# Softmax maximum and exponential of the router logits: once per half of a group instead of once per group

**Profiler page.** The page is one execution under the profiler, slowest core; times in us unless marked ns, Lnnn a source line. Parts: engine busy times, 40 slices in busy tenths (PEclk is TensorE's granted clock), DMA queues, the critical chain, the costliest instruction groups (busy, mean ns, idle before and its releaser), DMA issues. The chain is left out here.

```text
span 2547.2 us, 31842 instructions
## 1 busy us (share of the span) xinstructions
PE 2480.6 (97%) x11384; PEld 1852.8 (73%) x11384; DVE 1280.6 (50%) x2347; ACT 720.0 (28%) x1147; POOL 809.1 (32%) x830
## 2 busy tenths in 40 slices
PE   7999999999999999999998999999999999999997
PEld 5454555454545454677888889899999899999987
DVE  2244654636546455555434454464544555545554
ACT  0211221122221222322213333343433434334333
POOL 1211122203131303120033444454544545345343
PEclk9999999999999999999999999999999999999999
DMA  4101010111111111122355555565555656455453
GB/s 162 48 25 50 25 67 17 42 42 48 36 33 50 42 42 66 67 100 94 121 159 153 180 175 182 157 191 167 187 160 165 199 172 196 145 171 187 150 176 110
DMA packets 141616, 290.58 MB, mean 114 GB/s; under 512 B 25574, under 2 KB 33766, under 8 KB 140512
## 3 DMA queue, kind: packets, MB, share of 16 engines
q1 hardware_dynamic: 97216, 181.91, 22.0%
q0 software_dynamic: 44320, 107.64, 13.4%
HBM read 233.54 MB, written 77.10 MB: 122 GB/s over the span
## 5 line engine op out<-in xcount | busy, mean ns | idle before, releaser
L59 PE MATMUL ps_exp<-xeT_hi,ew_hi 128*128 x1472 | 495.9, 337 | 0.0
L61 PE MATMUL ps_exp<-xeT_hi,ew_lo 128*128 x1472 | 485.7, 330 | 0.0
L60 PE MATMUL ps_exp<-xeT_lo,ew_hi 128*128 x1472 | 485.1, 330 | 0.0
L1460 POOL DMA_INDIRECT out<-yo,slots x160 | 220.1, 1376 | 277.9 <-DVE yo L1611 242.6
L61 PEld LDWEIGHTS ps_exp<-xeT_hi,ew_lo 128*128 128x128 f32 x1472 | 276.9, 188 | 10.1
L60 PEld LDWEIGHTS ps_exp<-xeT_lo,ew_hi 128*128 128x128 f32 x1472 | 277.6, 189 | 9.1
L59 PEld LDWEIGHTS ps_exp<-xeT_hi,ew_hi 128*128 128x128 f32 x1472 | 277.2, 188 | 8.9
L1594 DVE TENSOR_TENSOR gate_e<-ps_exp,sil_e 128x320 f32<-128x320 f32 (+3 forms) x184 | 99.3, 539 | 326.1 <-ACT sil_e L1560 326.1
L950 PE MATMUL ps_att<-V,probsT 128*128 128x512 f32 x544 | 248.7, 597 | 5.8 <-ACT probsT L1037 5.2
L312 POOL DMA_INDIRECT xe<-xn,slots x165 | 161.4, 978 | 268.3 <-PE ps_exp L1470 194.6
L931 PE MATMUL ps_att<-xnT,QM 128*128 128x512 f32 (+3 forms) x640 | 244.6, 529 | 0.0
(11 more groups left out here) (192 smaller groups left out, 3699.8 us busy)
## 6 DMA issues: line engine op xcount, KB each, us to landing
w_raw<-in_L_ffn_w SPq DMA_DIRECT2D x98, 1024.0 KB, 5.4
XN<-in_x SPq DMA_DIRECT2D x8, 1024.0 KB, 5.7
T<-in_x SPq DMA_DIRECT2D x16, 512.0 KB, 3.6
x<-A SPq DMA_DIRECT2D x16, 512.0 KB, 2.8
xn<-H SPq DMA_DIRECT2D x16, 512.0 KB, 2.9
xn2T<-T SPq DMA_DIRECT2D x16, 512.0 KB, 3.2
xT<-xn2T SPq DMA_DIRECT2D x8, 1024.0 KB, 10.5
x1t<-x SPq DMA_DIRECT2D x8, 1024.0 KB, 6.3
```

The costliest lines, as they stand in the source:

```text
L59: pe.matmul(out, lhsT[0], rhs[0], start=start, stop=False)
L60: pe.matmul(out, lhsT[0], rhs[1], start=False, stop=False)
L61: return pe.matmul(out, lhsT[1], rhs[0], start=False, stop=stop)
L1460: pool.indirect_dma_start(out=out, out_offset=bass.IndirectOffsetOnAxis(ap=slots[:, e, t, 0:1], axis=0), in_=yo[:, t, :], in_offset=None, ...
```

**Timings so far.**

- median of 3 runs: 2545.91 us (2545.13 to 2547.14)
- profiled execution, its own time: 2548.89 us
- its span in the trace: 2547.2 us
- PE busy: 2480.6 us (97%)
- DVE busy: 1280.6 us (50%)
- ACT busy: 720.0 us (28%)
- POOL busy: 809.1 us (32%)
- mean granted TensorE clock: 0.991

**Computes.**

```python
def _gate(xf, wg):
    logits = xf @ wg.T                       # 32 experts
    scores = jax.nn.softmax(logits, axis=-1)
    sg = scores.reshape(-1, G, E // G)
    group_scores = sg.max(axis=-1)
    _, gtop = jax.lax.top_k(group_scores, LG)
    keep_g = jnp.sum(jax.nn.one_hot(gtop, G, dtype=jnp.float32), axis=1) > 0
    masked = jnp.where(keep_g[:, :, None], sg, -jnp.inf).reshape(-1, E)
    _, idx = jax.lax.top_k(masked, K)
    w = jnp.take_along_axis(scores, idx, axis=1)
    w = w / (w.sum(-1, keepdims=True) + 1e-09) * ROUTE_SCALE
    return (w.astype(xf.dtype), idx)

x = x + xattn(layernorm(x), ctx)             # self-attention, cross-attention, W1, norms
x = x + ffn(layernorm(x))                    # shared expert + routed experts
```

**Patch.** The step `lmax` (row maximum of the logits on DVE, exponential with its sum on ACT) leaves the chain of the whole group and becomes the last step of each half's chain: two reductions of 128x2x32 instead of one of 128x4x32, and the two exponentials of a half behind its own maximum. The semaphores `logits_made`, `lmax_ready` and `lexped` become one per half. The first transpose of a half waits for the exponential of that half of the group before instead of for that of the whole group; half 1 still waits for the ranks. The new `lmax` of group g waits in the list for `groups` of group g-1, which reads the same tiles. With these rules the list of tokens is placed anew.

```diff
@@ HALF_STEPS, GROUP_STEPS
-    ("turn3b", "pe", 0.45, 0.7), ("logits", "pe", 1.8, 0)]
+    ("turn3b", "pe", 0.45, 0.7), ("logits", "pe", 1.8, 0), ("lmax", "dve", 0.5, 0.7)]
 GROUP_STEPS = [
-    ("lmax", "dve", 0.5, 1.2), ("groups", "dve", 2.5, 0), ("keep", "dve", 2.0, 0), ("choose", "dve", 2.5, 0),
+    ("groups", "dve", 2.5, 0), ("keep", "dve", 2.0, 0), ("choose", "dve", 2.5, 0),
@@ token_places
             if g:
-                needs.append(("logits", g - 1, h))
+                needs.append(("lmax", g - 1, h))
         if i == 0 and h == 2:
-            needs += [("logits", g, 0), ("logits", g, 1)]
+            needs += [("lmax", g, 0), ("lmax", g, 1)]
             if g:
                 needs.append(("slots", g - 1, 2))
-        if name == "turn1a" and g:
-            needs.append(("lmax", g - 1, 2))
-            if h == 1:
-                needs.append(("place", g - 1, 2))
+        if name == "turn1a" and g and h == 1:
+            needs.append(("place", g - 1, 2))
+        if name == "lmax" and g:
+            needs.append(("groups", g - 1, 2))
@@ TensorE
                     if n == 0 and i == 0 and g:
-                        pe.wait_ge(s["lexped"], g)
+                        pe.wait_ge(s["lexped"][h], g)
                         if h:
                             pe.wait_ge(s["ranks_read"], g)
...
-                    mm.then_inc(s["logits_made"], 1)
+                    mm.then_inc(s["logits_made"][h], 1)
@@ ScalarE
                 elif name == "lmax":
-                    act.wait_ge(s["lmax_ready"], g + 1)
-                    for t in range(GT):
-                        last = act.activation(m["lexp"][:, t, :], ps[:, TK + t // 2, t % 2 * E:(t % 2 + 1) * E], ACT.Exp,
+                    act.wait_ge(s["lmax_ready"][h], g + 1)
+                    for i in range(2):
+                        t = 2 * h + i
+                        last = act.activation(m["lexp"][:, t, :], bank[:, i * E:(i + 1) * E], ACT.Exp,
                                               bias=m["lmax"][:, t:t + 1], scale=1.0,
                                               accum_out=m["lsum"][:, t:t + 1])
-                    last.then_inc(s["lexped"], 1)
+                    last.then_inc(s["lexped"][h], 1)
@@ VectorE
                 elif name == "lmax":
-                    dve.wait_ge(s["logits_made"], 2 * g + 2)
-                    lg = ps[:, TK:TK + 2, 0:2 * E].rearrange("p u (t e) -> p u t e", e=E)
-                    link(dve.tensor_reduce(m["lmax"][:].rearrange("p (u t) -> p u t", u=2), lg, AX.X, ALU.max))
-                    dve.tensor_scalar(m["lmax"][:], m["lmax"][:], -1.0, None, ALU.mult).then_inc(s["lmax_ready"], 1)
+                    dve.wait_ge(s["logits_made"][h], g + 1)
+                    link(dve.tensor_reduce(m["lmax"][:, half], bank[:, 0:2 * E].rearrange("p (t e) -> p t e", e=E),
+                                           AX.X, ALU.max))
+                    dve.tensor_scalar(m["lmax"][:, half], m["lmax"][:, half], -1.0, None, ALU.mult
+                                      ).then_inc(s["lmax_ready"][h], 1)
                 elif name == "groups":
-                    dve.wait_ge(s["lexped"], g + 1)
+                    both(dve, "lexped", g + 1)
```

More of the change, by code:

```diff
@@ L750, in attend_and_tokens @@
                  "q_made q_copied v_made v_copied scored max_linked max_ready exped p_turned p_copied pv_used "
-                 "rinv_ready a_ready linked stats_made eps_added logits_made "
-                 "lmax_ready lexped hot_made counted tri_zero tri_made iotas_made "
+                 "rinv_ready a_ready linked stats_made eps_added "
+                 "hot_made counted tri_zero tri_made iotas_made "
                  "bits_made ranks_read slots_ready scattered").split()
         half_names = ("var_ready rstd_ready h_ready turned T_copied cscored cmax_ready cexped cturned cp_copied c_made "
-                      "c_copied f_made f_copied x1_ready xn2_ready x1_stored xn_stored xnT_stored x_again").split()
+                      "c_copied f_made f_copied x1_ready xn2_ready logits_made lmax_ready lexped x1_stored xn_stored xnT_stored x_again").split()
         s = {n: sem(n + "_a") for n in names}
```

**Forecast.** TensorE was taken to bound the time; added DVE and ACT work summed to 0 on its path, and one gap filled net gave 2545.9 - 3 = 2543 us. The range was 2535 to 2552 us.

**Effect.** About level: a run takes 0.27% less time than it did.

The kernel after takes 2539.31 us (median of 16 runs, 2537.22 to 2543.05); the kernel before took 2546.68 us in the runs beside it (16 runs, 2541.48 to 2551.36). The ratio is 0.9973 with a 95% interval of 0.9966 to 0.9981: 0.27% faster, some 7 us. The range of the prediction holds it; the likeliest case, no change beyond 0.2%, was not what happened, and the gain is more than twice the 3 us that were forecast. So the two traces differ by 10.5 us of span, some 3 us more than the medians.

The account below looks back on a forecast made before the run.

Parts of the forecast that it names:

- the likeliest case: Whole kernel: time within 0.2% of the kernel before, chance 0.49; faster by over 0.2% had 0.33, slower 0.18.
- the 3 us that were forecast: Attention list: one gap of TensorE filled net, about 3 us less, from 2545.9 to 2543 us.
- TensorE bounds the stage: Where the change acts: TensorE busy nearly without a break, no wait of its first 1100 us for the exponential of the logits.
- the split semaphore: Semaphore of the logits: costs TensorE nothing by itself, its wait already moved away by the transpose's place in the list.
- the added work of DVE: DVE: eight added reductions and scalings, at most 3.7 us, on a half idle engine; 0 on the path.
- loads of the Exp table: ACT, between the shared expert's Silus: Exp table loads are added, off the path, costing 0 there.
- only the new list can move the time: Attention steps: added work sums to 0 on the path; half 0's transposes land elsewhere, so the list can move.
- the end of the routing moves little: Routing: half 1 still waits for the ranks, so its end moves little; no size given.
- a gap between the transposes of x and the first q: Attention groups: a token landing between x and q fills such a gap, worth 2.0 to 3.8 us.
- the 28 us that the prediction counted as open to another placement: TensorE stalls: 12.1 us before first q, 6.3 and 5.2 for copies of probabilities, 4.0 before W1.
- The price of slow clock behind a wait: TensorE: eight matmuls behind a 2.02 us gap took 5.40 us against 3.60; 1.8 us of clock per stall.
- the new list could have been worse: Desynchronised halves: two stalls behind unready DVE or ACT steps, 8.6 us more net, 2554 us; slower had chance 0.18.

**Why the gain came, and why it was forecast too small.**

**The main cause.** The kernel after is 0.27% faster because its tokens stand at new places in the list, under which TensorE spends less time at half speed: over all executions on record 6.0 of the 6.8 us by which the mean time fell are granted clock, and only 0.8 us is anything else (table below). The new list happens to avoid two places where TensorE waited long, 3.25 us at 678 us and 3.97 us at 1017 us, together 7.2 us, with about 4 us of half-speed clock right behind them; nearly all of these 7.2 us came back in smaller waits, the clock did not. It is not that a bank, or a semaphore, is free earlier. With the maximum and exponential of each half and a semaphore for each half, but the old list, the kernel took 2547.1 us, a ratio of 1.0 (0.999 to 1.0009) to the kernel before. With none of the change, but the two steps that blocked DVE and ACT at these places moved by one and two attention steps, it took 2534.0 us, 12.5 us less than before and 5 us less than with the change. This shows what the two places cost in the old list. That their absence is what the new list gained by is argued from it, and is not the whole story: another list for the kernel with the change had no wait of 3 us either and took 2545.2 us.

**How the two waits arose.** Each engine takes its instructions in order, so a token that waits on another engine holds up all that stands behind it. The timeline of the kernel before, around the first place (start us, us, instruction, idle before and who ended it):

```profile
670.80 2.46 DVE L334 BATCH_NORM_STATS2 x_stats<-XN 128x6 f32<-128x512 f32 x4
...
674.28 1.04 DVE L1278 TENSOR_REDUCE kept<-zero 128x128 f32<-128x512 f32 x1
...
676.06 0.42 DVE L1186 TENSOR_REDUCE cmax<-ps_att 128x2 f32<-128x256 f32 x1
...
676.72 0.37 ACT L1078 ACTIVATE T<-ps_att,cmax 128x128 f32<-128x128 f32 x1 [4.71 <-DVE cmax L1188]
...
677.42 0.37 ACT L1037 COPY probsT<-ps_att 128x256 f32<-128x256 f32 x1
...
677.85 2.93 PE L950 MATMUL ps_att<-V,probsT 128*128 128x512 f32 x3 [3.25 <-ACT probsT L1037]
```

DVE had the statistics of the next x and a router step ahead of the maximum of the cross scores; ACT stood 4.71 us before the exponential that needs this maximum, and behind that exponential stood the copy of the probabilities that TensorE needed. The input of that copy had been transposed at 670.78 us. With the exponential one attention step later in the list ACT made the copy first:

```profile
671.45 0.19 ACT L1060 ACTIVATION_READ_ACCUMULATOR probs<-ps_att,nmax 128x1 f32 x1
671.55 0.36 ACT L1040 COPY probsT<-ps_att 128x256 f32<-128x256 f32 x1
676.36 0.37 ACT L1081 ACTIVATE T<-ps_att,cmax 128x128 f32<-128x128 f32 x1 [4.45 <-DVE cmax L1192]
```

ACT still waits there, 4.45 us, but nobody waits for it. This move was worth 5.8 us (2539.8 us with the other move alone, 2534.0 us with both).

At the second place the blocked engine was DVE, behind a high part that ACT made from a load from DRAM. ACT, the kernel before:

```profile
1012.13 1.90 ACT L452 CAST x_hi_s<-xT 128x2048 fp32r<-128x2048 f32 x1 [4.34 <-DMA xT<-xn2T]
```

DVE and PE, the kernel before:

```profile
1014.06 2.29 DVE L456 TENSOR_TENSOR x_lo_s<-xT,x_hi_s 128x2048 fp32r<-128x2048 f32 x1 [3.87 <-ACT x_hi_s L452]
1016.27 0.68 DVE L1204 TENSOR_TENSOR A<-ps_att,b_sb 128x512 f32<-128x512 f32 x1
...
1017.10 6.21 PE L998 MATMUL ps_att<-W_sb,T 128*128 128x512 f32 x8 [3.97 <-DVE A L1204]
```

The first x of the shared expert arrived at 1012 us, its high part was made, then its low part, and only then did DVE empty the bank in which TensorE wanted to put the next product of W1. In the kernel after these W1 steps stand one attention step later, and TensorE does not wait for DVE there:

```profile
1011.47 3.70 PE L998 MATMUL ps_att<-W_sb,T 128*128 128x512 f32 x8 [0.42 <-ACT T L1072]
...
1020.55 3.60 PE L998 MATMUL ps_att<-W_sb,T 128*128 128x512 f32 x8
```

With the split of x alone moved two attention steps back in the kernel before, the time fell by 6.7 us. With the W1 steps moved instead, the wait went to the next token that needs DVE and was 6.06 us long. The Trainium skill, "Perfetto Trace Analysis", section "Sequencer Loop", describes a sequencer that reads one instruction after the other, with the instruction waiting for its semaphores; the traces agree, with 3.87 us of DVE idle while the bank of W1 stood full.

**The clock behind the waits.** Windows of 10 us of the kernel before, at the two places (us, busy time of PE, PEld, DVE, ACT and POOL, granted clock as a part of full speed, DMA share, GB/s):

```profile
676.00:686.00 10.00, 8.15 (x23) 4.28 (x24) 4.91 (x24) 1.39 (x6) 0.00 (x0) 0.83 0.00 0
...
1015.00:1025.00 10.00, 7.90 (x18) 3.85 (x19) 5.23 (x8) 0.97 (x2) 0.00 (x0) 0.66 0.31 116
```

Right behind the 3.97 us wait the eight matmuls of W1 took 6.21 us where 3.60 us is usual. The missing clock from 100 to 1040 us, as the sum over windows of 10 us of (1 - granted clock) x 10 us, is 10.2 us in the kernel before and 1.8 us in the kernel after. This is why PE's busy time fell by 8.1 us with the same matmuls: most of the difference between the two traces is clock, a small part waits (in the first 1100 us the waits behind attention steps fell from 14.1 + 6.3 + 5.2 + 4.0 + 1.2 + 0.2 = 31.0 us to 15.7 + 8.3 + 2.5 + 1.8 + 0.7 + 0.4 = 29.4 us). The Trainium skill, "TensorE: Matmul & The Clock Gate", section "What's actually happening", gives two levels of this clock, 1.2 and 2.4 GHz; the trace agrees, since the same 128x512 matmul of the q products took 592 ns in the median and 1222 ns at the longest.

The same holds over all executions, not only the profiled ones. Each run has its span and its mean granted clock; the missing clock of a run is (1 - clock) x span. The clock is on record to 0.001, so a single execution can be off by 1.3 us, a mean over ten or more by a few tenths, and the mean over four by somewhat more. The placing model's number in the last two rows is the delay between engines with which the tokens are placed, 0.7 instead of 0.8 us; it only makes another list. Means, in us:

| kernel | executions | time | missing clock | time less missing clock |
|---|---|---|---|---|
| before | 31 | 2546.3 | 20.4 | 2525.9 |
| after | 16 | 2539.5 | 14.4 | 2525.1 |
| the change's instructions on the old list | 10 | 2546.4 | 20.6 | 2525.8 |
| before, split of the first x two steps later | 9 | 2539.4 | 17.2 | 2522.2 |
| before, both blocking steps moved | 4 | 2534.0 | 14.6 | 2519.4 |
| before, placing model's number 0.7 | 10 | 2543.6 | 17.5 | 2526.1 |
| after, placing model's number 0.7 | 10 | 2545.1 | 19.6 | 2525.5 |

With both blocking steps moved by hand in the old list 6.5 us go outside the clock, close to the 7.2 us of the two waits, and 5.8 us of clock with them. The change has the gain in clock, 6.0 us, without the gain in waits. Between the lists that a model placed, with or without the change, nearly all of the difference is clock.

**The steps of the prediction, one by one.**

- That TensorE bounds the stage and that the split semaphore is worth nothing by itself: right, shown by the kernel with the change's instructions on the old list (ratio 1.0).
- That the added work of DVE, put at most at 3.7 us, costs nothing on the path: right, by the same run; the added DVE time was 2.6 us. That loads of the Exp table are added on ACT: wrong, and without effect on the time; there are ten table loads before and ten after.
- That only the new list can move the time: right, and shown. That the end of the routing moves little: right, the last slots were made at 1276.56 us after against 1273.83 us before.
- That a gap between the transposes of x and the first q would be filled by a token, worth 2.0 to 3.8 us: wrong. These gaps became one more, 15.7 us in 8 instead of 14.1 us in 7. This is the step that failed. In its place the runs showed 6.0 us less of missing clock and 0.8 us of all else. The two long waits, 7.2 of the 28 us that the prediction counted as open to another placement, did go, but smaller waits took their place. The prediction did not ask of each long wait what made it and whether this depended on the place of a token; for both it did. That its range held the measured time is therefore in part luck: the direction came from a list that happened to be better, and the 3 us from a gain that did not come.
- The price of slow clock behind a wait was taken from one gap, 1.8 us; behind the 3.97 us wait it was 2.6 us. The clock, which the prediction had only as an extra on the one gap that it took as filled, was the larger part of the outcome.
- That the new list could have been worse was a fair warning: with one number of the placing model at 0.7 instead of 0.8 us the kernel with the change took 2545.2 us and the one without it 2543.4 us, so nothing of the gain was left.

**What stays open.** The kernel with the change and the number at 0.7 us has no wait of 3 us or more in attention and still takes 5.9 us more than the one at 0.8 us. By the table 5.2 us of the means are missing clock; in the traces, from 100 to 1040 us, it is 5.1 us against 1.8 us, behind three waits of 2.02 us against one. Why the clock fell behind those and not behind others is open, and with it why this one list kept more clock than the other three that the model placed. Whether the later split of x would give the kernel after anything more was not tried.

**What to carry to other kernels.**

When a change redraws a static order of instructions on in-order engines, its time is first that of the new order: put the instructions of the change on the old order once, before crediting its idea. In the trace of before, take each wait of the bounding engine that is longer than the rest, and follow it back through the engine that was blocked to the instruction at which that engine itself stood idle; that instruction is the one to move, not the one that suffered (moving the W1 steps that suffered left a wait of 6.06 us, moving the split of x ahead of them left none). A load that the list places close to its first use on an engine with other duties blocks them all: two steps later it cost nothing here. And read the granted clock of all executions beside the waits: here two lists of the kernel after, whose waits from 70 to 1045 us came to 27.4 and 28.3 us, differed by 5.2 us of clock.

**What was not expected of the hardware.**

Whether TensorE's clock falls behind a short wait does not follow from the length of the wait alone. Over the eight profiled kernels of this study there are 47 waits of 2.0 us between the transposes of x and the first q product (from the second group on), all alike; behind 18 of them the next matmuls ran slow, and cost 1.8 us each, behind 29 not. Windows of the kernel before, behind two such waits:

```profile
534.00:544.00 10.00, 7.98 (x20) 3.65 (x19) 9.41 (x46) 3.30 (x7) 0.93 (x2) 0.83 0.22 84
597.00:607.00 10.00, 7.98 (x25) 3.86 (x24) 3.35 (x6) 2.51 (x4) 1.40 (x2) 1.00 0.01 0
```

Nor does it follow from the instructions. The kernel before and the one with the split of the first x two steps later have the same list up to the last tiles of attention, and the same waits up to 845 us, seven of 2.0 to 3.3 us after the first 100 us. Behind four of the seven one of the two profiled executions ran slow and the other did not. Two of them in the second trace, the later one at the place of the first window above:

```profile
203.62 5.40 PE L907 MATMUL ps_att<-xnT,M_qk 128*128 128x512 f32 x8 [2.02 <-ACT xnT L1043]
...
533.63 3.70 PE L907 MATMUL ps_att<-xnT,M_qk 128*128 128x512 f32 x8 [2.02 <-ACT xnT L1043]
```

In the kernel before the wait at 208 us was followed by full clock and the one at 536 us by a slow stretch. So some of the spread between executions of one kernel is this: of 43 executions of the kernel before, the five with a granted clock of 0.994 took 2541.6 to 2544.0 us, and the thirteen with 0.991 took 2546.4 to 2549.7 us. The profiled execution with the split two steps later is such a fast one: 2534.60 us with 0.995, where the median of that kernel is 2539.76 us.

The matmuls behind the wait at 704 us ran slow in all three traces that still had the 3.25 us wait ahead of it in the same list, and at full clock in the two traces without it. That a wait which is taken away saves clock behind a later one too is a guess from these five traces; it is not shown, as executions of one list differ by as much. Of seven waits between 3.2 and 6.1 us six were followed by a slow stretch. These counts come from one profiled execution of each kernel.
